# Decay arguments of a scan kernel from bf16 parts, its masks on VectorE out of PSUM, and three steps moved

**Profile.** One profiled execution on the slowest core, in us unless ns is written; L12 is line 12 of the kernel. 1 busy time (PEld: TensorE's weight loads), 2 busy tenths in 40 slices (PEclk: granted clock), 3 DMA queues, 4 the chain that ended last, 5 costly groups with the idle time before them and its releaser, 6 DMA issues. The chain is left out here.

```text
span 1802.5 us, 30714 instructions
## 1 busy us (share of the span) xinstructions
PE 1564.3 (87%) x8509; PEld 1243.8 (69%) x8510; DVE 1339.2 (74%) x2449; ACT 998.9 (55%) x2116; POOL 1328.5 (74%) x1392
## 2 busy tenths in 40 slices
PE   2899989999999999999999999999879962888881
PEld 1677767777777777777777777777668951666661
DVE  2333448888888888888888888888876837377775
ACT  2466555666666666666666666666522111355553
POOL 3354447888888888888888888888875734477764
PEclk9899999999999999999999999999989975999996
DMA  3000100010001100000001100000010030333331
GB/s 107 13 18 19 35 17 25 24 31 30 29 29 34 51 30 29 29 29 29 29 29 41 46 29 29 29 29 29 24 41 24 23 115 22 94 104 122 123 100 43
DMA packets 55740, 78.19 MB, mean 43 GB/s; under 512 B 6477, under 2 KB 48128, under 8 KB 55296
## 3 DMA queue, kind: packets, MB, share of 16 engines
q1 hardware_dynamic: 46496, 50.17, 8.5%
q0 software_dynamic: 9184, 27.28, 4.9%
HBM read 52.00 MB, written 26.35 MB: 43 GB/s over the span
## 5 line engine op out<-in xcount | busy, mean ns | idle before, releaser
L417 POOL TENSOR_TENSOR spread<-qkv,pr 128x2048 f32<-128x2048 f32 x52 | 235.4, 4527 | 9.8 <-POOL pr L1621 9.3
L425 DVE TENSOR_TENSOR em<-em,bc 128x1024 f32<-128x1024 f32 x32 | 130.6, 4082 | 80.4 <-ACT em L805 80.4
L805 ACT ACTIVATE em<-pY,ncum 128x128 f32<-128x128 f32 x512 | 138.8, 382 | 60.8 <-PE pY L514 60.8
L1151 DVE SCALAR_TENSOR_TENSOR pX<-xs,conv_w,pX 128x256 f32<-128x256 f32 x384 | 159.0, 481 | 15.8 <-ACT pX L977 14.6
L1103 DVE TENSOR_TENSOR spread<-qkv 128x2048 f32 (+1 forms) x64 | 152.7, 2386 | 10.8 <-issue 10.8
L1110 DVE TENSOR_REDUCE sc<-spread 128x128 f32<-128x2048 f32 x64 | 146.4, 2288 | 2.2
L525 PE MATMUL pZ<-dtx,em 128*128 128x64 f32 x1024 | 142.5, 262 | 0.0
L514 PEld LDWEIGHTS pY<-upto,da 128*128 128x128 f32 x1024 | 135.5, 192 | 5.0 <-issue 0.3
L514 PE MATMUL pY<-upto,da 128*128 128x128 f32 x1024 | 135.8, 276 | 0.0
L525 PEld LDWEIGHTS pZ<-dtx,em 128*128 128x128 f32 x1024 | 134.9, 192 | 0.0
L499 PE MATMUL pX<-w_in,xnT 128*128 128x512 f32 x256 | 118.6, 607 | 2.5 <-DVE qkv L1145 2.5
(11 more groups left out here) (324 smaller groups left out, 4350.1 us busy)
## 6 DMA issues: line engine op xcount, KB each, us to landing
xa<-in_x SPq DMA_DIRECT2D x32, 256.0 KB, 2.8
xr<-in_x SPq DMA_DIRECT2D x32, 256.0 KB, 3.1
rows_d<-x SPq DMA_DIRECT2D x32, 256.0 KB, 2.2
x1r<-rows_d SPq DMA_DIRECT2D x32, 256.0 KB, 3.1
rows_d<-h SPq DMA_DIRECT2D x32, 256.0 KB, 2.2
qkv<-in_w SPq DMA_DIRECT2D x2, 2048.0 KB, 10.2
w_in<-in_w_in SPq DMA_DIRECT2D x1, 1288.0 KB, 5.7
out<-y,idx POOLq DMA_INDIRECT x71, 2.5
```

The costliest lines, as they stand in the source:

```text
L417: engine.tensor_tensor(into[:, r, :, :].rearrange("p (h d) s -> p h d s", d=AD), vals[:, ring_of(p.unit(B2)), :, :].rearrange("p o (h d) s ...
L425: engine.tensor_tensor(em[:, r, :, :], em[:, r, :, :], bc[:, r, :].unsqueeze(1).to_broadcast([P, NH, P]), ALU.mult).then_inc(m_ok[r], 1)
L805: ins = nc.scalar.activation(em[:, r, hd, :], pY[:, hd // 4, (hd % 4) * P:(hd % 4 + 1) * P], ACT.Exp, bias=ncum[:, r, hd:hd + 1])
L1151: ins = v.scalar_tensor_tensor(xT_v[:, b, :, :], xs[:, b, :, k:k + P], conv_w[:, b, k:k + 1], xT_v[:, b, :, :], ALU.mult, ALU.add)
```

**Old kernel.**

| | before |
|---|---|
| median of 3 | 1801.88 us (1801.76 to 1803.28) |
| profiled execution | 1804.24 us, span 1802.5 us, mean granted clock 0.96 |
| TensorE matmul busy | 1564.3 us, 87% |
| VectorE busy | 1339.2 us, 74% |
| GpSimd busy | 1328.5 us, 74% |
| ScalarE busy | 998.9 us, 55% |

**Task.**

```python
proj = einsum('bld,pd->blp', rmsnorm(layernorm(x)), in_proj_w)     # z, x_ssm, B, C, dt_raw
x_conv = silu(causal_conv(x_ssm, taps=4)); xh = x_conv.reshape(batch, L, 8, 64)
dt = softplus(dt_raw + dt_bias); dA = exp(-exp(A_log) * dt); dtx = dt[..., None] * xh
def step(h, inp):
    h = h * dA_t[:, :, None, None] + dtx_t[..., None] * B_t[:, :, None, :]
    y_t = einsum('bhpn,bhn->bhp', h, C_t)
y = (ys + D * xh) * silu(z);  out = residual + y @ out_proj_w.T
```

**Change tried.**

- `da` is written three times side by side, and one f32 matmul gives the running sums transposed: 48 rows (3 parts, 2 rows, 8 heads) by 128 positions.
- VectorE splits these in place into three bf16 parts (round, subtract, round, subtract, round; `later` is 0 or -1 for a partition and leaves the earlier parts alone).
- The arguments are then made of bf16 matmuls: the mask, -cum[s] for four heads in one matmul of 512 columns, and cum[t] for each head. The bias of the exponential is gone, and a row's exponential is one instruction of 1024 elements.
- C.B stays in PSUM (pV); it is computed at the head of the next pass. Both masks are on VectorE and read it there. Before, one was on GpSimd and one on VectorE, from a copy.
- The x projection comes right after xnT, in two halves, ahead of the B, dt and C projections; ScalarE's copy and first tap follow it.
- The second row's q k v go to pW and the free half of pY instead of pX.

```diff
@@ tensor
             def args(p, r):
+                rows = slice(0, PARTS * HEADS)
                 for half_ in range(2):
+                    first = r * NH + 4 * half_
                     nc.tensor.matmul(pY[:, half_, :], ident_h[:], future[:].unsqueeze(1).to_broadcast([P, 4, P]),
                                      start=True, stop=False, skip_group_check=True)
+                    nc.tensor.matmul(pY[:, half_, :], cumT_h[rows, :], less_of[rows, first:first + 4].unsqueeze(2).to_broadcast([PARTS * HEADS, 4, P]),
+                                     start=False, stop=False, skip_group_check=True)
                     for i in range(4):
-                        hd = 4 * half_ + i
-                        mm = nc.tensor.matmul(pY[:, half_, i * P:(i + 1) * P], da[:, r, hd:hd + 1].to_broadcast([P, P]),
-                                              upto[:], start=False, stop=(i == 3), skip_group_check=True)
+                        mm = nc.tensor.matmul(pY[:, half_, i * P:(i + 1) * P], head_of[rows, first + i:first + i + 1].to_broadcast([PARTS * HEADS, P]),
+                                              cumT_h[rows, :], start=False, stop=(i == 3), skip_group_check=True)
...
                 if p.runs(A2):
+                    pe.wait_ge(cbT_sb, p.now(A2))
+                    pe.wait_ge(yin_ok, p.prev(A2, 2))
+                    for r in range(2):
+                        mm = nc.tensor.matmul(pV[:, r * P:(r + 1) * P], cb_new[:, 1, r, :], cb_new[:, 0, r, :], start=True, stop=True)
+                    mm.then_inc(bc_ps, 1)
...
+                    nc.tensor.matmul(pV[0:PARTS * HEADS, CUMT:CUMT + P], da[:, :, :, :].rearrange("p a r h -> p (a r h)"), upto[:],
+                                     start=True, stop=True).then_inc(cum_ps, 1)
...
+                    pe.wait_ge(parts, p.now(A2, SPLIT))
                     args(p, 0).then_inc(arg_ps, 1)
...
-                    bank_free(pe, p, (bc_sb, p.now(A1)), (decay, p.now(A2, DECAY)))
+                    pe.wait_ge(m_ok[1], p.now(A2))
+                    pe.wait_ge(decay, p.now(A2, DECAY))
                     inter(p, 1, pV[:, :]).then_inc(inter_ps, 1)
-                    pe.wait_ge(m_ok[1], p.now(A2))
...
-                    bank_free(pe, p, (xhT_ok, p.now(A1)), (xh_sb, p.now(A2)), (qkv_sb, p.prev(B1, 2)), (v_sb, p.prev(B1, 2)))
-                    project(pX[:, 0, :], lambda k: xbT[:, k, 1, :], w_qkv, KC, 0, 2 * DM)
-                    project(pX[:, 1, 0:DM], lambda k: xbT[:, k, 1, :], w_qkv, KC, 2 * DM, DM).then_inc(qkv_ps, 1)
+                    bank_free(pe, p, (yin_ok, p.prev(A2, 2, 1)), (cbT_sb, p.now(A1)), (lg_sb, p.now(B4)), (qkv_sb, p.prev(B1, 2)))
+                    project(pW[:, :], lambda k: xbT[:, k, 1, :], w_qkv, KC, 0, 2 * DM)
+                    pe.wait_ge(v_sb, p.prev(B1, 2, 1))
+                    project(pY[:, 1, DM:2 * DM], lambda k: xbT[:, k, 1, :], w_qkv, KC, 2 * DM, DM).then_inc(qkv_ps, 1)
@@ scalar
-                for hd in range(NH):
-                    ins = nc.scalar.activation(em[:, r, hd, :], pY[:, hd // 4, (hd % 4) * P:(hd % 4 + 1) * P], ACT.Exp,
-                                               bias=ncum[:, r, hd:hd + 1])
-                return ins
+                return nc.scalar.activation(em[:, r, :, :].rearrange("p h t -> p (h t)"), pY[:, :, :].rearrange("p a t -> p (a t)"), ACT.Exp)
...
-                    copy(bc[:], pV[:, 0:2 * P].rearrange("p (r t) -> p r t", r=2)).then_inc(bc_sb, 1)
@@ vector
+            def mask(p, r):
+                dve.wait_ge(exp_ok, p.prev(A2, 2, r + 1))
+                dve.wait_ge(bc_ps, p.now(A2))
+                v.tensor_tensor(em[:, r, :, :], em[:, r, :, :], pV[:, r * P:(r + 1) * P].unsqueeze(1).to_broadcast([P, NH, P]),
+                                ALU.mult).then_inc(m_ok[r], 1)
+            def rounded(p, n, source):
+                if n > 0:
+                    dve.wait_ge(parts, p.prev(A2, SPLIT, 2 * n))
+                v.tensor_copy(cumT_h[split, :], source).then_inc(parts, 1)
+            def rest(p, n, source):
+                dve.wait_ge(parts, p.prev(A2, SPLIT, 2 * n + 1))
+                v.scalar_tensor_tensor(cumT[split, :], cumT_h[split, :], later[split, n:n + 1], source, ALU.mult, ALU.add).then_inc(parts, 1)
...
+                    dve.wait_ge(arg_ps, p.prev(A2, 2))
+                    rounded(p, 0, cum_rows)
                 if p.runs(B1):
...
                     norm_stats(ln_b, lambda n: p.prev(B1, 2, n), x1, st_b, mv_b)
+                if p.runs(A2):
+                    rest(p, 0, cum_rows)
                 if p.runs(A1):
...
                     norm_stats(ln_a, lambda n: p.prev(A1, 2, n), xa, st_a, mv_a)
...
-                    v.tensor_scalar(ncum[:].rearrange("p r h -> p (r h)"), pV[:, 0:16], -1.0, None, ALU.mult).then_inc(decay, 1)
+                    rest(p, 1, cumT[split, :])
+                    rounded(p, 2, cumT[split, :])
                 if p.runs(B2):
                     scores(p)
...
                 if p.runs(B2):
                     total(p)
+                if p.runs(A2):
+                    mask(p, 0)
...
                 if p.runs(B2):
                     context(p, 0)
                 if p.runs(A2):
+                    mask(p, 1)
+                if p.runs(A2):
                     between(p, 0, pW[:, :])
@@ gpsimd
-                if p.runs(A2):
-                    mask(pool, g, p, 0)
...
-                    g.tensor_tensor(da[:], dt[:], neg_a[:].unsqueeze(1).to_broadcast([P, 2, NH]), ALU.mult).then_inc(da_ok, 1)
+                    g.tensor_tensor(da[:, :, :, :], dt[:].unsqueeze(1).to_broadcast([P, PARTS, 2, NH]),
+                                    neg_a3, ALU.mult).then_inc(da_ok, 1)
```

More of the change, by code:

```diff
@@ L52 @@
 NEG = -1.0e30
+CUM = 2 * P
+CUMT = CUM + 32
+PARTS, HEADS = 3, 2 * NH
 class Schedule:
@@ L154, in program @@
         neg_a = sb("neg_a", [P, NH])
+        neg_a3 = neg_a[:].unsqueeze(1).unsqueeze(1).to_broadcast([P, PARTS, 2, NH])
         d_skip = sb("d_skip", [P, NH])
@@ L176, in program @@
         rows_of_part = sb("rows_of_part", [P, EXP], BF16)
+        later = sb("later", [P, 2])
+        head_of, less_of = sb("head_of", [P, HEADS], BF16), sb("less_of", [P, HEADS], BF16)
         o_b3 = sb("o_b3", [P, DM], BF16)
@@ L209, in program @@
         cb = sb("cb", [P, 2, 2, P])
-        bc = sb("bc", [P, 2, P])
         mr = sb("mr", [P, 2, 2])
-        da = sb("da", [P, 2, NH])
+        da = sb("da", [P, PARTS, 2, NH])
+        cumT, cumT_h = sb("cumT", [P, P]), sb("cumT_h", [P, P], BF16)
         sm = sb("sm", [P, 3, 2, NH])
-        ncum = sb("ncum", [P, 2, NH])
         ex = sb("ex", [P, 3, 2, NH])
@@ L326, in program @@
         kept_a_ok = sem("kept_a_ok")
-        bc_ps, bc_sb = sem("bc_ps"), sem("bc_sb")
+        bc_ps = sem("bc_ps")
         DECAY = 2
+        parts = sem("parts")
+        SPLIT = 5
+        CONV = TAPS + 1
         z_ps, sz_ok, arg_ps, exp_ok = (sem(n) for n in ("z_ps", "sz_ok", "arg_ps", "exp_ok"))
@@ L419, in weighted @@
                                  pr[:, r, :, :].unsqueeze(2).to_broadcast([P, AH, AD, ROWS]), ALU.mult).then_inc(pv_ok[r], 1)
[L421 to L426, removed]
         def stages(it):
@@ L572, in drain @@
                     pe.wait_ge(hb_ok, p.now(B4))
-                    bank_free(pe, p, (cbT_sb, p.prev(A1)), (lg_sb, p.prev(B4)))
+                    bank_free(pe, p, (qkv_sb, p.prev(B1, 2)), (cbT_sb, p.prev(A1)), (lg_sb, p.prev(B4)))
                     transposes(pWt, h, KC).then_inc(hT_ps, 1)
@@ L605, in body @@
                 if p.runs(A2):
-                    pe.wait_ge(da_ok, p.now(A2))
[L607 to L610, removed]
+                    pe.wait_ge(cbT_sb, p.now(A2))
[3 more added lines that the diff above has]
+                    mm.then_inc(bc_ps, 1)
+                    pe.wait_ge(da_ok, p.now(A2))
+                    rhs = da[:, 0, :, :].rearrange("p r h -> p (r h)")
+                    nc.tensor.matmul(pV[:, CUM:CUM + 16], upto[:], rhs, start=True, stop=True)
+                    nc.tensor.matmul(pV[:, CUM + 16:CUM + 32], ones[:], rhs, start=True, stop=True)
+                    nc.tensor.matmul(pV[0:PARTS * HEADS, CUMT:CUMT + P], da[:, :, :, :].rearrange("p a r h -> p (a r h)"), upto[:],
+                                     start=True, stop=True).then_inc(cum_ps, 1)
                 if p.runs(B3):
@@ L615, in body @@
                     pe.wait_ge(hb_ok, p.now(B4))
-                    bank_free(pe, p, (yin_ok, p.prev(A2, 2)), (cbT_sb, p.prev(A1)), (lg_sb, p.prev(B4)))
+                    bank_free(pe, p, (qkv_sb, p.prev(B1, 2)), (yin_ok, p.prev(A2, 2)), (cbT_sb, p.prev(A1)), (lg_sb, p.prev(B4)))
                     transposes(pWt, h, KC).then_inc(hT_ps, 1)
@@ L620, in body @@
                     pe.wait_ge(v_sb, p.prev(B1, 2))
-                    bank_free(pe, p, (qkv_sb, p.prev(B1, 2)), (v_sb, p.prev(B1, 2)), (xhT_ok, p.prev(A1)), (xh_sb, p.prev(A2)))
+                    bank_free(pe, p, (xhT_ok, p.prev(A1)), (xh_sb, p.prev(A2)))
```

(111 more changed lines are left out.)

**Estimate beforehand.** TensorE was taken to set the 40.4 us unit; 1.65 us of arguments plus 0.92 us of wait made 2.6 us, of which 2.1 us were kept: 67 us over 32 units, so 1735 us, range 1708 to 1772 us.

**Effect.** Faster: a run takes 4.4% less time than it did.

The kernel after takes 1722.59 us (median of 4, 1721.35 to 1723.65) against 1802.31 us before beside it: a ratio of 0.9557, 95% interval 0.954 to 0.9573. That is 80 us less; 67 us less were predicted.

The account below looks back on a forecast made before the run.

Parts of the forecast that it names:

- Four halves save 1.9 us a unit: TensorE's decay arguments: bf16 matmuls save 1.9 us a unit; the new f32 transposed sum gives back about 0.25 us.
- the price of a half: Half a row of decay arguments on TensorE: estimated at 0.21 + 0.21 + 4 x 0.05 = 0.63 us, from 1.10 us.
- With free banks for q k v the 0.92 us goes too: TensorE's idle time before the second row's q k v, until the SiLU leaves that bank: 0.92 us a unit vanishes.
- None of these bounds the unit: VectorE loses about 1 us, GpSimd its 2.35 us mask, ScalarE's sixteen exponentials become two; this only keeps TensorE fed.
- The context sum will catch part of an earlier TensorE: The context sum, last on VectorE, will hold up an earlier TensorE, so 2.1 of the 2.6 us are kept.
- The mask: VectorE's masks: 4.72 us before; two masks out of PSUM should cost some 1.2 us each.
- the five splitting steps: VectorE's splitting of the running sums into bf16 parts: about 1.1 us together.
- The way to the slower side: VectorE's splitting steps and masks delay TensorE: some 3 us of new waits a unit, about 1815 us; chance slower 0.08.

**Why the prediction was right, and which of its terms were not.**

The time of 1722.59 us lies inside the predicted range of 1708 to 1772 us, 12 us below the predicted 1735 us. The direction was right, and so was it that TensorE loses waits and work. That TensorE by itself sets the unit is true of the kernel after; before, it did so only together with VectorE's queue. The split of the gain was wrong, and that the sum came out so near is in part luck, since its errors cancelled.

**The main cause.** The larger part of the gain is TensorE's waits, not its smaller work. Before, TensorE was idle 1.44 us of each 40.4 us unit, 0.92 us before the second row's q k v, whose bank pX the SiLU still held, and 0.52 us before the transposes of VectorE's context sum (VectorE's reduction of the weighted attention values); after, it is busy 114.50 of 114.50 us. With only the arguments put back to f32 matmuls the kernel takes 0.967 of before, so 3.3% of the 4.4% come without the new arguments. TensorE is idle for 0.10 us in 117.00 us there, and a unit takes 38.78 us: 1.4 of the 1.6 us by which it is shorter are waits that vanished. The arguments are the other 1.1%. The free banks alone did not bring this (1.0032 of before); together with taps 1 and 2 moved ahead in VectorE's queue the kernel took 0.9871 of before, and with GpSimd's mask moved to VectorE as well 0.9812.

**"Four halves save 1.9 us a unit", less 0.25 us: too much.** A half is half a row of decay arguments: after the change two bf16 matmuls of 512 columns and four of 128, priced by their columns. Measured are 4 x (1.10 - 0.86) = 0.96 us, less 0.35 us for the transposed sum, so 0.6 us a unit against 1.65 us; putting the arguments back costs 0.61 us a unit, which agrees. The step that failed is the price of a half, 0.63 us where 0.86 us were measured. The four matmuls of 128 columns take 0.32 us together, 0.08 us each and not 0.05, and the first bf16 matmul is followed by the second only after 0.31 us, not 0.21. A weight load of the 48 rows takes 0.094 us, one of 128 rows 0.097 us: fewer rows made it hardly shorter, and the stream of short matmuls, each with a weight load, didn't run at the pace of its columns. The Trainium skill, "TensorE: Matmul & The Clock Gate", section "Back-to-back issue gap", gives about 81 ns for a 128-column matmul in such a stream, and its section "LDWEIGHTS (loading the stationary operand)" says that the load's time goes by columns and not by rows; the trace agrees with both (80 ns; 94 against 97 ns).

**"With free banks for q k v the 0.92 us goes too": true only together with VectorE's part.** With the second row's q k v put into the free banks and nothing else changed, the time was 1.0032 of before: the wait before q k v vanished, and the wait for the context sum grew from 0.52 to 1.7 us. In the kernel after, putting q k v back into pX costs 1.0% (0.53 us a unit). The two waits were one loop through both engines seen in two places, so they could not be priced by themselves.

**"None of these bounds the unit": wrong, as to VectorE's order.** The prediction took VectorE and GpSimd to have slack, so that TensorE alone counted. VectorE was busy for only 106.57 of 121.20 us, and about 3 x (4.72 - 1.16) = 10.7 us of that were a wait hidden in its mask. But close to the end of its unit stands the sum that TensorE's next unit needs, and in front of that sum stood the carry (the addition of TensorE's new state to the kept one), which waited 0.9 us for TensorE, with 3.35 us of convolution taps behind it. Moving taps 1 and 2 ahead of the carry, on top of the free banks, brought the time from 1.0032 to 0.9871 of before. Moving GpSimd's mask to VectorE as well brought it to 0.9812.

**"The context sum will catch part of an earlier TensorE": the opposite.** The prediction took 0.5 us a unit off its sum for it. The whole change removed that wait of 0.52 us too (0.0 us after): VectorE's busy time fell by (106.57 - 101.62) / 3 = 1.65 us a unit against TensorE's 0.8 us, its stop at the carry went, and it now waits itself 1.5 us a unit for GpSimd. With the measured terms the sum is 0.6 + 0.92 + 0.52 = 2.0 us a unit; 2.1 us were predicted, and 2.2 us were measured. So arguments priced 1.05 us too high stood against 0.5 us taken off and 0.52 us not counted. Of the 13 us between the predicted gain of 67 us and the measured 80 us, some 4 us lie in the units; the rest lies outside the steady part, most of it in the filling of the pipeline, which began 7.8 us sooner and which the prediction left out.

**The mask: the price was right, the reason for it was not given.** Out of PSUM it takes 1.19 us (1.2 predicted), and the five splitting steps take 0.27 + 0.31 + 0.22 + 0.38 + 0.22 = 1.4 us (1.1 predicted). The 4.72 us of before were a wait inside the instruction: it ended 1.1 us after GpSimd's weighting (GpSimd's product of the attention's values and probabilities), and with GpSimd's mask moved away, so that it began 2.32 us behind that weighting instead of 0.89, it took 3.28 us and again ended 1.1 us after it. The new order puts the second mask behind the first context sum, where it starts before the second weighting. With C.B read from an SBUF copy there, it kept 1.2 to 1.4 us, but the weighting behind it took 5.51 instead of 4.52 us, and the kernel lost 1.0%. The Trainium skill, "SBUF — State Buffer", section "Who interferes with whom", says that a VectorE instruction with two SBUF inputs and a GpSimd instruction that reads SBUF exclude each other for a whole instruction, and that the one issued first wins; the traces agree in both orders (4.72 instead of 1.16 us for the mask, 5.51 instead of 4.52 us for the weighting).

**The way to the slower side did not come.** It was that the splitting steps and both masks on VectorE would reach TensorE late. In one unit the last splitting step ends at 783.43 us, and TensorE takes up the arguments at 785.06 us, 1.6 us later; no wait of TensorE for a mask shows.

What stays open: with q k v in the free banks, the taps ahead of the carry and GpSimd's mask on VectorE, the kernel stands at 0.9812, and with everything but the new arguments at 0.9671. The 1.4% between them were not divided among C.B left in PSUM and computed at the head of the unit, the second mask behind the first context sum, the x projection and the first tap earlier, and some moves on ScalarE. The runs show that the last 0.33 us of wait for the context sum went in that step, that the second mask fell from 3.28 to 1.19 us, and that an SBUF copy of C.B alone costs 1.0%.

**What to carry to other kernels.**

Where the engine that sets the time has two short waits on others, follow each of them back along the other engine's queue before adding them up: removing one may only lengthen the other, and the cure can be the order of instructions on an engine that is 12% idle. Look in an in-order queue for an instruction that waits, with long independent work behind it and, at the end, what the limiting engine needs. An instruction with a duration several times that of others of like size can be a wait in disguise: compare its end with the end of another engine's instruction. And price short matmuls by the distance of starts in a trace, weight load included, not by columns.

**What the runs showed of the hardware that was not expected.**

- A VectorE product of two SBUF operands that took 1.16 us where nothing held it up took 4.72 and 3.28 us when it began during a GpSimd product of 4.5 us, and ended 1.1 us after it. When VectorE began first, the GpSimd product took 5.51 instead of 4.52 us. With one operand in PSUM, overlapping the start of the same GpSimd product, they took 1.21 and 4.52 us. Small GpSimd instructions were held up too: one of 0.20 us took 2.34 us beside a VectorE product of 2.29 us.
- A weight load of 48 rows in bf16 took 0.094 us, one of 128 rows 0.097 us, and 128-column matmuls with a load each followed one another at 0.08 us.
- A wait that shows as 0.26 us before a matmul and as 1.1 us before its weight load cost 0.53 us a unit: there the idle time before the matmul alone understates it.
